# Vision tower layer: patches loaded tile by tile on ScalarE's queue, fourteen warm-up products, and another order of every engine's calls

### What does this kernel compute?

```python
h = concatenate([cls, patchify(x) @ W.T + b]) + pos_embedding          # 592 x 256, patches of 768

n = layernorm(h)
q, k, v = n @ Wq, n @ Wk, n @ Wv                                        # 8, 4, 4 heads of 128
q, k = (a * cos + rotate_half(a) * sin for a in (q, k))
attn = softmax(where(causal, -inf, q @ k.T * 128 ** -0.5))
h = h + (attn @ v) @ Wo

n = layernorm(h)
shared = sum(gelu(n @ shared_up[s].T) @ shared_down[s].T for s in range(2))
gate = the softmax of n @ router_w.T where it is among the top 4, else 0
routed = sum(gate[e] * (gelu(n @ routed_up[e].T) @ routed_down[e].T) for e in range(16))
return h + shared + routed
```

### What does the change do?

The patches are stored in memory and on chip tile by tile, so that a partition's bytes of one tile lie together. Tiles 1 to 4 are loaded by four transfers from ScalarE's queue, behind tile 0 and the added rows; before, three transfers of SyncE's queue brought them. Fourteen warm-up products take the place of seven. The lists of calls of all five engines get another order; no call is added or dropped. The diff is cut to the loads and to the parts of the lists where the order changes most; the lists of the expert stage change in the same manner.

```diff
-WARM_UPS = 7
+WARM_UPS = 14
...
-        x_sb = sb("x_sb", [P, KP, T], F32, early)
+        x_sb = sb("x_sb", [P, KP * T], F32, early)
...
-        l_later_x = [sem(f"l_later_x{n}") for n in range(3)]
+        l_later_x = [sem(f"l_later_x{n}") for n in range(TILES - 1)]
...
+        def patches(i, c, d):
+
+            return slice(i * P * KP + c * TN[i], i * P * KP + d * TN[i])
...
             sp.dma_start(auxs_sb[:], aux_sel).then_inc(l_aux, 16)
-            for n, (a, z) in enumerate(((P, 2 * P), (2 * P, 3 * P), (3 * P, T))):
-                sp.dma_start(x_sb[:, :, a:z], xT[:, :, a:z]).then_inc(l_later_x[n], 16)
             sp.dma_start(ident[:], ident_in).then_inc(l_const, 16)
...
GpSimd
-            for n in range(0, 18):
+            for n in range(0, 13):
                 sine(n)
             normalise(0, 0)
+            for n in range(13, 18):
+                sine(n)
             normalise(0, 1)
             normalise(1, 0)
-            for n in range(18, 21):
+            for n in range(18, 22):
                 sine(n)
             normalise(1, 1)
-            for n in range(21, 24):
-                sine(n)
+            sine(22)
             normalise(2, 0)
+            sine(23)
             normalise(2, 1)
             normalise(3, 0)
             normalise(3, 1)
+            low_parts(0)
             normalise(4, 0)
             normalise(4, 1)
+            low_parts(1)
+            low_parts(2)
             normalise(5, 0)
             normalise(5, 1)
-            for n in range(0, 18):
+            for n in range(3, 18):
                 low_parts(n)
...
ScalarE
             for k, (c, d) in enumerate(CHUNK_LOADS):
-                act_e.dma_start(x_sb[:, c:d, 0:P], xT[:, c:d, 0:P]).then_inc(l_x[k], 16)
+                act_e.dma_start(x_sb[:, patches(0, c, d)], xT[:, patches(0, c, d)]).then_inc(l_x[k], 16)
             act_e.dma_start(aux_sb[:], aux_w).then_inc(l_aux, 16)
+            for i in range(1, TILES):
+                act_e.dma_start(x_sb[:, patches(i, 0, KP)], xT[:, patches(i, 0, KP)]).then_inc(l_later_x[i - 1], 16)
...
             heads_high(1, 0)
-            exps(3, 0)
             heads_high(1, 1)
             keep_pT(2, 0)
+            for n in range(0, 3):
+                high_parts(n)
+            heads_high(2, 0)
+            exps(3, 1)
             keep_pT(2, 1)
-            exps(3, 1)
-            high_parts(0)
             exps(4, 0)
-            heads_high(2, 0)
             heads_high(2, 1)
+            inv_std(5)
             keep_pT(3, 0)
-            inv_std(5)
             keep_pT(3, 1)
+            high_parts(3)
+            turned_high(5)
             exps(4, 1)
-            for n in range(1, 4):
-                high_parts(n)
...
VectorE
             norm_stats(1)
             constants(0)
+            norm_apply(1)
             constants(1)
-            norm_apply(1)
             norm_stats(2)
+            turned_low(0)
+            turned_low(1)
+            norm_apply(2)
             qkv_low(0)
-            norm_apply(2)
-            turned_low(0)
             norm_stats(3)
-            turned_low(1)
+            qkv_low(1)
             turned_low(2)
-            for n in range(1, 4):
-                qkv_low(n)
+            qkv_low(2)
+            qkv_low(3)
             norm_apply(3)
+            norm_stats(4)
             cosine(0)
             cosine(1)
-            norm_stats(4)
...
             add_residual(0)
             heads_low(2, 0)
-            heads_low(2, 1)
             norm_stats(5)
             less_max(4, 1)
             norm_apply(5)
+            heads_low(2, 1)
+            inv_sum(4, 0)
+            less_max(5, 0)
+            turned_low(5)
             inv_sum(4, 1)
-            add_residual(1)
-            norm_stats(6)
-            turned_low(5)
-            norm_apply(6)
             heads_low(3, 0)
             heads_low(3, 1)
-            less_max(5, 0)
             less_max(5, 1)
             inv_sum(5, 0)
             inv_sum(5, 1)
-            turned_low(6)
+            add_residual(1)
+            norm_stats(6)
             add_residual(2)
             norm_stats(7)
+            norm_apply(6)
+            norm_apply(7)
             heads_low(4, 0)
             heads_low(4, 1)
-            norm_apply(7)
+            turned_low(6)
             turned_low(7)
...
TensorE
-                if 0 < i < TILES - 1:
+                if i > 0:
                     pe.wait_ge(l_later_x[i - 1], 16)
...
-                    nc.tensor.matmul(ps, x_sb[:, k, tile(i)], wp_sb[:, k, :], start=(k == 0), stop=False)
+                    nc.tensor.matmul(ps, x_sb[:, patches(i, k, k + 1)], wp_sb[:, k, :], start=(k == 0), stop=False)
...
             turn_norm(0)
+            turn_norm(1)
             tokens(3)
             tokens_added(3)
-            turn_norm(1)
             turn_norm(2)
...
             turn_probs(3, 0)
             turn_probs(3, 1)
-            project_out(1)
-            turn_probs(4, 0)
+            scores(5, 0)
+            scores(5, 1)
             turn_norm(5)
             attend(3, 0)
             attend(3, 1)
-            scores(5, 0)
-            scores(5, 1)
+            project_out(1)
+            project_out(2)
+            turn_probs(4, 0)
             turn_probs(4, 1)
-            turn_norm(6)
-            project_out(2)
             attend(4, 0)
             attend(4, 1)
             turn_probs(5, 0)
+            turn_norm(6)
+            turn_norm(7)
             turn_probs(5, 1)
             attend(5, 0)
             attend(5, 1)
-            turn_norm(7)
             project_out(3)
             project_out(4)
...
     xT = xT.reshape(KP, P, T).transpose(1, 0, 2)
+    xT = np.concatenate([xT[:, :, i * P:i * P + TN[i]].reshape(P, KP * TN[i]) for i in range(TILES)], axis=1)
```

More of the change, by code:

```diff
@@ L502, in _ @@
             qkv_high(0)
-            qkv_high(1)
+            turned_high(0)
+            turned_high(1)
             inv_std(2)
@@ L506, in _ @@
             keep_tokens(1)
-            for n in range(0, 3):
-                turned_high(n)
+            qkv_high(1)
+            keep_tokens(2)
+            turned_high(2)
+            qkv_high(2)
+            qkv_high(3)
             inv_std(3)
-            qkv_high(2)
-            keep_tokens(2)
-            qkv_high(3)
             for n in range(0, 3):
@@ L516, in _ @@
             inv_std(4)
-            swap(3)
-            swap(4)
+            for n in range(3, 6):
+                swap(n)
+            keep_tokens(4)
             turned_high(3)
-            swap(5)
             turned_high(4)
-            keep_tokens(4)
             for n in range(6, 9):
@@ L529, in _ @@
             keep_v(1)
+            exps(0, 0)
+            swap(12)
+            swap(13)
             keep_v(2)
-            exps(0, 0)
-            for n in range(12, 15):
-                swap(n)
-            keep_v(3)
[L535 to L539, removed]
+            swap(14)
+            swap(15)
+            exps(0, 1)
+            swap(16)
+            swap(17)
+            exps(1, 0)
+            keep_v(3)
@@ L540, in _ @@
             swap(18)
             swap(19)
+            keep_pT(0, 0)
+            exps(1, 1)
             keep_v(4)
             keep_v(5)
-            keep_pT(0, 0)
-            keep_pT(0, 1)
             swap(20)
             swap(21)
+            exps(2, 0)
+            keep_pT(0, 1)
+            keep_pT(1, 0)
+            swap(22)
+            swap(23)
             heads_high(0, 0)
             heads_high(0, 1)
-            swap(22)
-            swap(23)
-            keep_pT(1, 0)
             keep_pT(1, 1)
-            exps(2, 0)
@@ L568, in _ @@
             keep_pT(3, 1)
+            high_parts(3)
+            turned_high(5)
             exps(4, 1)
-            for n in range(1, 4):
-                high_parts(n)
-            keep_pT(4, 0)
[L573 to L577, removed]
+            heads_high(3, 0)
+            keep_turned(5)
+            exps(5, 0)
+            heads_high(3, 1)
+            exps(5, 1)
+            inv_std(6)
+            keep_pT(4, 0)
@@ L578, in _ @@
             keep_pT(4, 1)
-            exps(5, 0)
-            exps(5, 1)
-            turned_high(6)
+            inv_std(7)
             heads_high(4, 0)
-            keep_turned(6)
             heads_high(4, 1)
             keep_pT(5, 0)
-            inv_std(7)
+            turned_high(6)
             keep_pT(5, 1)
+            keep_turned(6)
+            turned_high(7)
             heads_high(5, 0)
             heads_high(5, 1)
-            turned_high(7)
             keep_turned(7)
             inv_std(8)
+            turned_high(8)
@@ L593, in _ @@
             inv_std(9)
-            turned_high(8)
+            keep_turned(8)
             gelu(0)
             turned_high(9)
-            keep_turned(8)
+            for n in range(1, 4):
+                gelu(n)
             keep_turned(9)
-            for n in range(1, 7):
-                gelu(n)
+            gelu(4)
+            gelu(5)
```

(156 more changed lines are left out.)

20 lines of the change are left out of this document (7 added, 13 removed).

### What does the profiler show before the change?

How to read it: one execution, slowest core, us unless ns; L and a number is a source line. 1 busy time by engine, 2 the same in 40 slices (tenths; PEclk the granted TensorE clock), 3 DMA queues, 4 the chain that set the end, 5 groups by cost and what they waited for, 6 DMA issues and landing times.

```text
span 165.0 us, 3245 instructions
## 1 busy us (share of the span) xinstructions
PE 152.5 (92%) x1102; PEld 141.9 (86%) x1102; DVE 133.9 (81%) x340; ACT 95.1 (58%) x230; POOL 55.4 (34%) x58
## 2 busy tenths in 40 slices
PE   7799798999999699999985999999999999999990
PEld 2578587997988598999984999999999999999990
DVE  0266999899889999999997375689699969968893
ACT  3006687997667678559563039867556358365500
POOL 0000025735559364262094000043704633415100
PEclk9999999999999999999998699999999999999999
DMA  5999800000000008990000000000000000000004
GB/s 151 332 353 357 343 1 4 2 2 0 4 0 0 0 0 292 420 422 21 0 0 0 4 0 2 0 6 0 0 0 6 0 0 0 4 0 0 4 0 147
DMA packets 7329, 11.86 MB, mean 72 GB/s; under 512 B 834, under 2 KB 5138, under 8 KB 7186
## 3 DMA queue, kind: packets, MB, share of 16 engines
q1 hardware_dynamic: 6354, 11.14, 18.9%
q10 hardware_dynamic: 960, 0.52, 1.1%
HBM read 11.05 MB, written 0.61 MB: 71 GB/s over the span
## 4 chain that ended last, share of the span: by engine, by line
PE 57%; DVE 20%; ACT 8%; issue 5%; SPq 4%; DMA 4%; DVEq 0%; ACTq 0%
PE bank L1047 46%; DVE qk L697 5%; DMA mask_f<-mask_in 4%; ACT swapped L451 3%; ACT swapped L450 3%; PE bank L1163 3%; DVE h L802 3%; DVE qk L690 2%; DVE hn L673 2%; PE bank L1136 2%; DVE smax L714 2%; SPq L323 2%; PE bank L1069 2%; DVE wo_lo L830 1%; SPq L322 1%
## 5 line engine op out<-in xcount | busy, mean ns | idle before, releaser
L372 POOL TENSOR_TENSOR exp_lo<-ffn_sb,exp_hi 128x512 fp32r<-128x512 f32 x18 | 24.3, 1360 | 45.2 <-ACT exp_hi L479 45.2
L802 DVE SCALAR_TENSOR_TENSOR h<-bank,gate,h 128x256 f32<-128x256 f32 (+1 forms) x80 | 32.6, 472 | 3.0 <-PE bank L1047 2.7
L356 POOL TENSOR_TENSOR swapped<-swapped,sin_sb 128x296 f32<-128x296 f32 x24 | 21.0, 886 | 37.9 <-ACT swapped L451 37.6
L1047 PE MATMUL bank<-exp_hi,act_hi 128*128 128x256 f32 (+1 forms) x90 | 25.4, 282 | 0.0
L1047 PE MATMUL bank<-exp_lo,act_hi 128*128 128x256 f32 (+1 forms) x90 | 25.3, 281 | 0.0
L1047 PE MATMUL bank<-exp_hi,act_lo 128*128 128x256 f32 (+1 forms) x90 | 25.3, 281 | 0.0
L1047 PE MATMUL bank<-hnT_hi,exp_hi 128*128 128x256 f32 (+1 forms) x72 | 22.1, 306 | 0.0
L1047 PE MATMUL bank<-hnT_hi,exp_lo 128*128 128x256 f32 (+1 forms) x72 | 21.5, 298 | 0.0
L1047 PE MATMUL bank<-hnT_lo,exp_hi 128*128 128x256 f32 (+1 forms) x72 | 21.5, 298 | 0.0
L782 DVE TENSOR_TENSOR act_lo<-act,act_hi 128x256 fp32r<-128x256 f32 (+1 forms) x36 | 16.5, 486 | 4.8 <-ACT act_hi L491 4.3
L488 ACT ACTIVATE act<-bank 128x256 f32<-128x256 f32 (+1 forms) x36 | 15.2, 422 | 8.5 <-PE bank L1047 8.0
(11 more groups left out here) (94 smaller groups left out, 377.6 us busy)
## 6 DMA issues: line engine op xcount, KB each, us to landing
ffn_sb<-w_ffn SPq DMA_DIRECT2D x6, 768.0 KB, 9.1
wqkv_sb<-w_qkv SPq DMA_DIRECT2D x4, 512.0 KB, 7.1
wo_sb<-w_o SPq DMA_DIRECT2D x1, 1024.0 KB, 10.1
x_sb<-xT SPq DMA_DIRECT2D x2, 384.0 KB, 6.3
x_sb<-xT SPq DMA_DIRECT2D x1, 624.0 KB, 7.7
out<-h SPq DMA_DIRECT2D x2, 256.0 KB, 2.2
wp_sb<-wpT SPq DMA_DIRECT2D x1, 384.0 KB, 4.6
wp_sb<-wpT SPq DMA_DIRECT2D x1, 256.0 KB, 3.1
```

The lines of the kernel that those rows point to most:

```text
L356: nc.gpsimd.tensor_tensor(swapped[:, n % 3, :], swapped[:, n % 3, :], sin_sb[:], ALU.mult).then_inc(qk_sin, 1)
L372: nc.gpsimd.tensor_tensor(exp_lo[:, e % SPLIT_RING, :], ffn_sb[:, e, :], exp_hi[:, e % SPLIT_RING, :].bitcast(F32), ALU.subtract).then_inc ...
L802: last = nc.vector.scalar_tensor_tensor(h[r, i, :], y, gate[r, i, one], h[r, i, :], ALU.mult, ALU.add)
L1047: last = nc.tensor.matmul(ps, a, b, start=(n == 0 and m == 0), stop=(n == len(pairs) - 1 and m == 2 and not more))
```

### How long did it take before?

| what | value |
| --- | --- |
| median of 3 runs | 167.95 us (167.35 to 170.6) |
| profiled execution, its time | 167.21 us |
| profiled execution, span | 165.0 us |
| TensorE busy | 152.5 us (92%) |
| VectorE busy | 133.9 us (81%) |
| ScalarE busy | 95.1 us (58%) |
| GpSimd busy | 55.4 us (34%) |

### What did the forecast say?

TensorE was taken to bound the kernel, with only its waits and lowered clock to win. Gains of 4.5 us less 1.0 us for the warm-up gave 3.5 us, 168.0 to 164.5 us; predicted 164.4 us, range 161.3 to 167.6 us.

### Did it help?

The changed kernel takes 160.7 us, the median of 4 runs (160.13 to 161.26), against 168.29 us of the kernel before (167.35 to 170.6). The ratios here leave out executions that took over 1.5% longer than the fastest one of the same kernel, most of which had a low TensorE clock, so that they can differ from the quotient of two medians.

What follows compares the result with a forecast made beforehand.

Steps and rivals of the forecast that it cites:

- What bounds the kernel: Whole kernel: TensorE bounds it, busy throughout from 97 to 155 us; only waits and clock can be won, at most 8.4 us.
- hn behind GpSimd's four exp_lo calls: Second norm: VectorE's hn call stands behind GpSimd; moving exp_lo 0 to 2 earlier wins 1.5 of TensorE's 1.9 us wait.
- The waits for the cosine products: Rotary stage: VectorE's rope_add pair stands behind GpSimd; the change wins back 0.8 of TensorE's 1.6 us of waits.
- The clock: After the hn wait, 89 to 97 us: granted clock 0.79 costs 1.7 us, of which 1.2 us comes back.
- The front: Kernel start: earlier ident and mask win 1.0 of 1.8 us for hnT_lo and h; more warm-up products cost 1.0 us.
- the seven further warm-up products: Kernel start: 0.45 us each, 3.2 us against 1.3 us of hidden waits, part at the higher rate; charged 1.0 us.
- The sum: Whole kernel: gains of 4.5 us less a charge of 1.0 us make 3.5 us less, 168.0 to 164.5 us.
- The way to a slower kernel: Warm-ups cost their whole 1.9 us, three exp_hi calls delay the attention, all gains go: 170 us; chance of slower 0.06.

### Why was the prediction wrong: the waits went almost whole, and the clock with them?

The main cause of the gain is the new order of the calls, which took away TensorE's waits. With the loads and the warm-up of before and only the order new, the kernel took 161.36 us against 167.67 us, a ratio of 0.9606, while the whole change measured 0.9567 and the new loads and warm-up alone 0.9981. TensorE's waits fell from 7.0 us to 1.5 us between the two profiles, without the one for zeros at the start, and with them went 3.4 us at half the clock, which cost 1.7 us. The direction was forecast rightly, and the forecast gain was half of the measured one: 164.4 us predicted, 160.7 us measured.

- **What bounds the kernel: right in the main.** The claim was that TensorE works nearly without a gap, that the expert stage has nothing to win because TensorE is busy all the time there, and that only waits ahead of it and the lowered clock can be won, 8.4 us at most. The gain of 7.1 us in span is under that ceiling. But the expert stage was put at nothing and gave 0.5 us: from the first router product to the last product, the same calls took 64.7 us before and 64.2 us after, and every profile with the old or the new order has the same figure within 0.1 us. TensorE's products overlap, so being busy did not show that no time could be won. What in the order of this stage does it was not isolated.
- **hn behind GpSimd's four exp_lo calls: mechanism right, share too small.** I took 1.5 of 1.9 us. The claim was that VectorE's call that makes hn of a tile in the second norm stands still while GpSimd makes the low parts of the expert weights, and that moving three of these earlier frees it. The wait went whole, and hn took 0.41 us in place of 2.38 us. With only GpSimd's first exp_lo call held until that hn was made, the kernel before became 1.9 us faster (ratio 0.9885, 0.9806 to 0.9965). With the three early exp_lo calls put back behind the normalisations, the changed kernel became 2.5 us slower (ratio to before 0.9714 against 0.9567), hn took 2.63 us, and TensorE waited 1.9 us for it and the next one.
- **The waits for the cosine products: mis-sized.** I took 0.8 of 1.6 us, and all 1.6 us went. It was not one call that did it. With only two of VectorE's additions moved out of GpSimd's run, the long addition of 2.75 us vanished and the kernel was not faster (ratio 1.0112, 0.9996 to 1.0227), since ScalarE then waited 2.73 us for the additions. The changed order moves sines, normalisations, swaps, maxima and TensorE's scores together. Which of these moves is the needed one was not isolated.
- **The clock: mis-sized, and tied to one wait.** I charged 1.7 us to the stretch behind the hn wait and took 1.2 us of it, from one profile; all 1.7 us went. Over executions the clock varies, and the time with it. Of the 20 executions of the kernel before that were timed beside the experiments, three had a mean granted clock of 0.996 and took 166.36 to 166.52 us, nine had 0.985 to 0.990 and took 167.12 to 167.87 us, and the other eight, at 0.969 to 0.980, took 168.64 to 170.43 us. The changed kernel had 0.999 to 1.000 in all four. So the median execution of before lost 1 to 2 us to the clock: 1.1 us by its time against those at 0.996, and as an estimate 0.013 x 165 = 2.1 us by its mean clock of 0.987. And the low stretch isn't bound to one wait: with the hn wait taken away alone, it came at 58.8 to 62.2 us, behind the cosine waits, and only the wait was won. With the order alone changed, three of four executions were at 0.994 or more, and the fourth at 0.984. So it mostly stays away when few waits are left, and that is a gain that no single row shows.
- **The front: the size of the waits right, their cure and the charge for the warm-up wrong.** I took 1.0 of 1.8 us for hnT_lo and h, and 1.8 - 0.4 - 0.5 = 0.9 us went, the 0.4 us being a new wait for hn. I had counted the earlier ident and mask as the cure. They did come earlier (ident was cast at 13.23 us in place of 13.91 us), but with the old loads and the new order the time from the second tile to the last product was 144.8 us against 144.7 us. The wait for hnT_lo is in none of the three profiles with the new order, and in those with the old order it is 0.4 to 1.5 us with the old loads and 0.3 us with the new ones, whose front was as late as in the one with 0.4 us. So in these profiles the order is what cures it, and that 0.9 us came out near my 1.0 us is in part luck. Then I priced the seven further warm-up products at 0.45 us each, 3.2 us, and charged 1.0 us net of the waits that they hide. They took 4.68 - 3.17 = 1.5 us, and the second tile began only 0.2 us later (9.31 us against 9.10 us), because the products that follow them found their data there and ran without a stop. The new loads and warm-up alone made no difference (0.9981, 0.9934 to 1.0028), and the start of the second tile wandered between profiled executions, from 9.1 to 10.8 us with the old loads and from 9.3 to 10.6 us with the new ones.
- **The sum.** Against my 3.5 us the span lost 7.1 us, 3.6 us more. Of these, the wait for hn gave 0.4 us more than I took, the cosine waits 0.8, the clock 0.5 (1.7 against 1.2 in the profiled pair), the warm-up 0.8, the expert stage 0.5, the wait for probsT 0.2 (I had no term for it) and the time behind the last product 0.2, while hnT_lo and h gave 0.1 less: 3.3 us. The remaining 0.3 us stands in no listed wait, and no run isolates it.
- **The way to a slower kernel**, three exp_hi calls of ScalarE, now ahead of heads_high(2, 0), that delay the attention, did not come: TensorE has no wait for heads or their low parts.

The failed step is thus the size of the terms: the discount. The waits for hn and the cosine products and the lowered clock were given a share of a half to four fifths (1.5, 0.8 and 1.2 us) without a row that spoke for the rest staying, and they went whole (1.9, 1.6 and 1.7 us). A charge of 1.0 us was set against them at the front, where 0.2 us was measured, and the expert stage was put at nothing, where 0.5 us was won.

On the lock-out itself the Trainium skill, "SBUF — State Buffer", section "Who interferes with whom", says that a VectorE instruction with two inputs in on-chip memory contends with a GpSimd instruction that reads there, and that one in a two-port mode does so too. The traces agree: where they met a GpSimd call already in work, qk<-qk,swapped (up to 2.75 us in place of 0.46 us) and hn (2.38 us in place of 0.41 us) were stretched, while smax<-bank, probs<-bank,smax and qk<-bank,cos_sb kept their length in the middle of GpSimd's runs (0.61, 0.62 and 0.43 us). The same section says that the pair of ports is held for the whole instruction. Here VectorE waited for more than one: with the exp_lo calls put back in the changed kernel, the hn call of 81.25 us stood for 2.63 us, to 83.88 us, through three of the four exp_lo calls of about 1.25 us (78.78 to 83.73 us), and finished only behind the last of them.

### What carries over to other kernels?

These are the lessons of one kernel. When a tuned kernel's main engine is nearly full, list its waits and its lowered-clock stretches, and price a reordering at their sum, with a discount only where a row shows why a wait must stay. Take the cost of the clock from several executions, and not from one profile. Look for VectorE calls that are several times their usual length, and see whether GpSimd works without a gap beside them; put there what reads a matmul bank, or break the run. Where a ring of buffers ties several engines together, moving one engine's calls can move the wait and win nothing, as it did for the two additions here, while the joint new order took the wait away.

### What did the runs show of the hardware that was not expected?

- A VectorE call of the kinds named above that comes while a GpSimd call is in work is locked out until GpSimd's run without gaps ends, not only for one instruction. A rope_add of the kernel before, VectorE's addition of the rotary stage, stood for 2.75 us, from 52.05 to 54.80 us, with GpSimd busy from 51.91 to 54.47 us over three calls. In the eight profiles every such stretched call ended 0.1 to 0.4 us behind the run, whether it met one call or three. It goes the other way round too: in the kernel before two rope_adds, in work from 57.04 us, took their usual 0.83 us, and the sine that GpSimd began at 57.25 us took 1.30 us in place of 0.8 us.
- After TensorE had stood still for 1.9 us, to 88.76 us, the granted clock fell to 0.50 (1.2 GHz) from 89.9 to 93.3 us in the profiled execution of the kernel before. In that of the same kernel with the new loads and warm-up, the same 1.9 us wait, to 89.59 us, was followed by a clock of 1.00. The same wait costs 1.7 us more in one execution and nothing in another.
- A mean granted clock below 1.00 need not cost anything. With the order alone changed the profiled execution had 0.994, and its only low stretch began at 157.6 us, 2 us behind TensorE's last product.
- Fourteen products of zeros took 4.68 us in one execution and 5.66 us in another, and seven took 3.0 to 3.2 us. They began 0.43 us apart at first, in the one up to 4.1 us and in the other up to 5.9 us, and then 0.2 us apart. So further ones were cheaper than the first seven, and by how much varied between executions.
